# Four-layer graph network: layer 0 attention as one block of 64 units, and the slice softmax of two feed-forwards two steps ahead

## The diff under test

In the attention, the loop and its blocks go. One block holds all 64 units; q, k, v, the turned weights and the output have two buffers, and TensorE works in the order product of unit u - 1, transposes of unit u, one piece of a later step's projections, scores of unit u + 2. LayerNorm runs two steps ahead. VectorE takes over the copy of the right half of the turned weights.

```diff
+    UNITS = STEPS * G4
-        def body(i, s, other):
-            with nc.Block() as block:
+        with nc.Block() as block:
+            @block.tensor
...
+                for u in range(UNITS):
+                    n, t = u // G4, u % G4
+                    if u:
+                        attended(u - 1)
+                    turned(u)
+                    if t == 0 and n + 1 < STEPS:
+                        key(n + 1)
+                    if t == 1 and n + 1 < STEPS:
+                        value(n + 1)
+                    if u + 2 < UNITS:
+                        scores(u + 2)
+                    if t == 2 and n + 2 < STEPS:
+                        turn(n + 2)
+                    if t == 3 and n + 2 < STEPS:
+                        query(n + 2)
...
+                def attended(u):
+                    pe.wait_ge(s["lead_read"], 4 * (n + 1))
+                    for half in (1, 0):
+                        pe.wait_ge(s["pT_right" if half else "pT_left"], u + 1)
...
+            @block.scalar
+                for u in range(UNITS):
+                    if u + 1 < UNITS:
+                        exponentials(u + 1)
+                    left(u)
...
+            @block.vector
+                for u in range(UNITS):
+                    if t == 0 and n + 2 < STEPS:
+                        stats(n + 2)
+                    if t == 1 and n + 2 < STEPS:
+                        scaled(n + 2)
+                    if u:
+                        added(u - 1)
+                    right(u)
+                    inverse(u)
+                    if t == 0 and n + 1 < STEPS:
+                        key(n + 1)
+                    if u + 2 < UNITS:
+                        masked(u + 2)
```

```diff
 def slices_turn_tensor(core, pe, s, n):
     if n:
-        pe.wait_ge(s["st_ready"], n)
+        pe.wait_ge(s["xnT_ready"], n)
+    if n >= 2:
+        pe.wait_ge(s["st_ready"], n - 1)
 def token_sums_tensor(core, pe, s, a, n, b):
     pe.wait_ge(s["sw_ready"], G4 * n + NT * (b + 1))
+    pe.wait_ge(s["exp_done"], G4 * (n + 1) - b)
 def slice_tokens_tensor(core, pe, s, a, n):
+    if n + 1 < STEPS:
+        pe.wait_ge(s["xnT_ready"], n + 2)
# layer 1, scalar
                     heads(i)
+                    if n < STEPS:
+                        token_sums_scalar(core, act, s, a, n, 0)
                     attention(i, 0)
                     attention(i, 1)
+                    if n < STEPS:
+                        token_sums_scalar(core, act, s, a, n, 1)
+                        turned_weights_scalar(core, act, s, a, n, 0)
# layer 0, scalar
+                    if m < STEPS:
+                        exponentials_scalar(core, act, s, a, m, 0)
                     act.wait_ge(s["yg_ready"], i + 1)
                     nc.scalar.activation(yv[:, 3, :], yv[:, 2, :], ACT.Square, accum_out=ms[:, 0:1])\
                         .then_inc(s["ms_ready"], 1)
+                    if m < STEPS:
+                        exponentials_scalar(core, act, s, a, m, 1)
# layer 0, vector
                     projected_copy(core, dve, nc.vector.tensor_copy, s, a, i, 1, P_BANKS)
+                    if m < STEPS:
+                        largest_vector(core, dve, s, a, m, 3)
+                        normalise_vector(core, dve, s, a, m, 2)
                     returned_vector(core, dve, s, a, i, OUT_BANK)
+                    if m < STEPS:
+                        normalise_vector(core, dve, s, a, m, 3)
# layer 0, tensor
-                    pe.wait_ge(s["z_half"], i + 1)
-                        last = nc.tensor.matmul(PS[:, 7, 0:H8], xc[:, k, :], fcd[:, k, :],
+                        last = nc.tensor.matmul(PS[:, 6, N:N + H8], xc[:, k, :], fcd[:, k, :],
```

More of the change, by code:

```diff
@@ L797, in attended, with first_half @@
                     last.then_inc(s["os_psum"], 1)
+                def first_half(m):
+                    for t in range(G4):
+                        logits_tensor(core, pe, s, a, m, t)
                 slices_turn_tensor(core, pe, s, 0)
-                for t in range(G4):
-                    logits_tensor(core, pe, s, a, 0, t)
+                first_half(0)
+                slices_turn_tensor(core, pe, s, 1)
                 for b in range(PAIR):
@@ L860, in _ @@
                     turned_weights_scalar(core, act, s, a, 0, t)
-                slices_turn_scalar(core, act, s, 1)
+                for t in range(G4):
+                    exponentials_scalar(core, act, s, a, 1, t)
                 for i in range(STEPS):
-                    n = i + 1
-                    more = n < STEPS
+                    n, m = i + 1, i + 2
                     act.wait_ge(s["stT_psum"], i + 1)
@@ L881, in _ @@
                         .then_inc(s["attnT_ready"], 1)
-                    if more:
-                        token_sums_scalar(core, act, s, a, n, 1)
+                    if n < STEPS:
+                        for t in range(1, G4):
+                            turned_weights_scalar(core, act, s, a, n, t)
                     act.wait_ge(s["os_psum"], i + 1)
```

589 lines of the change are left out of this document (313 added, 276 removed).

## The program it belongs to

```
# layer 0, graph part: attention with 4 heads of 32, masked by the adjacency
scores = einsum('bhid,bhjd->bhij', q, k) / sqrt(32) + mask
out = einsum('bhij,bhjd->bhid', softmax(scores), v)

# feed-forward of layers 0 and 1: every node is spread over 64 slices in each of 8 heads
sw = softmax((xm @ W_slice.T + b_slice) / temp, axis=-1)
snorm = sw.sum(2)
st = einsum('bhnc,bhng->bhgc', fx, sw) / (snorm + 1e-05)[..., None]
ot = _hydra(st, ...)      # layer 0: convolution, two-way scan, gate, RMS norm, projection
                          # layer 1: attention among the 64 slice tokens
out = einsum('bhgc,bhng->bhnc', ot, sw)
out = out @ out_w.T + out_b
```

## Where the time went without the edit

| | us |
|---|---|
| median of three runs | 6423.12 (6405.51 to 6426.92) |
| the profiled execution's own time | 6437.63 |
| its span, first to last instruction | 6435.8 |
| attention of layer 0, first projection to last add | 641.1 |
| feed-forward of layer 0, fifteen steps | 871.9 |
| feed-forward of layer 1, fifteen steps | 559.8 |

### Profiler output for the unedited kernel

One profiled execution on the slowest core, in us unless ns is written; L12 is line 12 of the kernel. 1 busy time (PEld: TensorE's weight loads), 2 busy tenths in 40 slices (PEclk: granted clock), 3 DMA queues, 4 the chain that ended last, 5 costly groups with the idle time before them and its releaser, 6 DMA issues. The chain is left out here.

```text
span 6435.8 us, 86738 instructions
## 1 busy us (share of the span) xinstructions
PE 4624.3 (72%) x25942; PEld 3503.7 (54%) x25942; DVE 3872.6 (60%) x18520; ACT 1898.3 (29%) x4853; POOL 726.0 (11%) x957
## 2 busy tenths in 40 slices
PE   5777588888767776999888888888886010268585
PEld 4666366566544544888666666656564010146464
DVE  3333455555335554454788878878787999635223
ACT  2333233333224443455222222233232000012132
POOL 0000000000100000000111101100001000027332
PEclk6555688888888887999899999999898555699798
DMA  1000000000000001000000000000000000001355
GB/s 31 0 0 0 29 1 1 1 1 1 2 8 1 1 1 42 1 1 1 1 1 1 1 1 1 1 2 1 1 1 1 0 1 1 2 8 49 116 169 185
DMA packets 84797, 107.19 MB, mean 17 GB/s; under 512 B 13064, under 2 KB 64912, under 8 KB 84368
## 3 DMA queue, kind: packets, MB, share of 16 engines
q1 hardware_dynamic: 75152, 82.89, 4.3%
q0 software_dynamic: 9216, 19.19, 0.8%
HBM read 78.68 MB, written 23.37 MB: 16 GB/s over the span
## 5 line engine op out<-in xcount | busy, mean ns | idle before, releaser
L1945 PE MATMUL PS<-xnT,l2f_w 128*128 128x512 f32 x1024 | 555.7, 669 | 0.0
L1950 PE MATMUL PS<-l2f_w,l2f_hT 128*128 128x128 f32 x4096 | 537.7, 288 | 7.0 <-DVE l2f_acc L2101 7.0
L2019 ACT ACTIVATE l2f_hT<-PS,l2f_b 128x512 f32<-128x512 f32 x512 | 351.0, 686 | 565.2 <-PE PS L1945 544.7
L1950 PEld LDWEIGHTS PS<-l2f_w,l2f_hT 128*128 128x128 f32 x4096 | 498.3, 200 | 7.4 <-issue 7.4
L2900 POOL TENSOR_TENSOR hh_scalars<-hh_scalars,hh_half 128x1 f32<-128x1 f32 x256 | 169.8, 663 | 1457.5 <-DVE hh_scalars L2911 1457.5
L1654 PE MATMUL PS<-l2g_hT,l2g_wih 128*128 128x128 f32 (+3 forms) x1152 | 304.7, 417 | 12.0 <-DVE l2g_hT L1790 12.0
L1945 PEld LDWEIGHTS PS<-xnT,l2f_w 128*128 128x128 f32 x1024 | 191.5, 208 | 139.5 <-issue 139.5
L301 PE MATMUL PS<-l0g_v,l0g_pT 128*128 128x32 f32 x1024 | 223.4, 393 | 47.6 <-issue 35.1
L301 PEld LDWEIGHTS PS<-l0g_v,l0g_pT 128*128 128x128 f32 x1024 | 216.8, 322 | 71.0 <-issue 71.0
L1654 PEld LDWEIGHTS PS<-l2g_hT,l2g_wih 128*128 128x128 f32 x1152 | 220.4, 199 | 62.3 <-DVE l2g_hT L1790 20.1
L1710 ACT ACTIVATE l2g_gates<-PS,l2g_bias 128x128 f32<-128x128 f32 (+3 forms) x576 | 202.0, 423 | 157.7 <-PE PS L1660 120.0
(11 more groups left out here) (682 smaller groups left out, 11270.5 us busy)
## 6 DMA issues: line engine op xcount, KB each, us to landing
l3f_pk<-L_ffn_pack_dram SPq DMA_DIRECT2D x71, 580.0 KB, 3.9
l3f_xs<-routed_rows SPq DMA_DIRECT2D x71, 132.0 KB, 2.2
l3f_yb<-routed_y SPq DMA_DIRECT2D x32, 256.0 KB, 4.3
l2f_w<-L_ffn_W_dram SPq DMA_DIRECT2D x16, 256.0 KB
out_dram<-x_resident SPq DMA_DIRECT2D x16, 256.0 KB, 4.5
l0f_inw<-L_ffn_hy_in_w_T_dram SPq DMA_DIRECT2D x1, 2336.0 KB, 8.8
routed_y<-l3f_y,l3f_slot POOLq DMA_INDIRECT x142, 3.5
routed_rows<-l3f_rows,l3f_at POOLq DMA_INDIRECT x128, 2.3
```

The source lines that it names most:

```text
L1945: nc.tensor.matmul(PS[:, 2 + k, :], w1[:, e, k * PT:(k + 1) * PT], core.xnT[:, :], start=True, stop=True).then_inc(s["h_psum"], 1)
L1950: last = nc.tensor.matmul(PS[:, e_bank(e), t * PT:(t + 1) * PT], hT[:, e % 2, k, t * PT:(t + 1) * PT], w2[:, e, k, :], start=(k == 0), sto ...
L2019: nc.scalar.activation(hT[:, e % 2, k, :], PS[:, 2 + k, :], ACT.Gelu, bias=b1[:, e, k:k + 1]).then_inc(s["gelu_done"], 1)
```

## Expected

TensorE, often at a low clock, was taken to come nearest to filling the edited stages. From 6437.6 us, attention -237, layer 0 feed-forward +50 and layer 1 -40 gave 6210.6, or 6196 at the median; range 6085 to 6340.

## On the chip

The edit saved 4.1% of the run time.

The changed kernel takes 6157.86 us (median of 4 runs, 6152.5 to 6166.3), the kernel before 6425.02 on the same chip: a ratio of 0.9589, 95% interval 0.9562 to 0.9615. The forecast, 6196, is 0.6% above it. The profiled executions have spans of 6435.8 and 6151.3 us, 284.5 apart, which is 17 more than the 267.2 between the medians.

| stage (us) | before | after | change | forecast |
|---|---|---|---|---|
| attention of layer 0, first projection to last add | 641.1 | 308.1 | -333 | -237 |
| feed-forward of layer 0, its first product to the first of layer 1's graph stage | 1000.9 | 1091.8 | +91 | +50 |
| feed-forward of layer 1, its first product to its last | 641.2 | 590.6 | -51 | -40 |
| all behind it (one semaphore clear added) | 3933.6 | 3943.8 | +10 | 0 |

The account below looks back on a forecast made before the run.

Parts of the forecast that it names:

- rival A: Layer 0 attention at the high clock level throughout: stage 318 us, 86 less than forecast, total 6110; chance 0.13.
- in the first two units of each step TensorE waits about a microsecond for `right`: Layer 0 attention: TensorE waits about a microsecond for VectorE's right-half copy ahead of the product, letting the clock fall.
- 18.7 us of VectorE's time a step: Layer 0 attention: VectorE's present 15.3 us, plus 2.8 for four copies and four waits of 0.15.
- the 0.4 of the work: Layer 0 attention: share put at the low clock level, 0.4 x 32.9 + 0.6 x 19.5 = 24.9 us a step.
- my mean of two levels: Layer 0 attention: clock changes level within every step, averaging near the middle of 0.57 and 0.86; stage 404 us.
- 11.7 of waits: Layer 0 feed-forward, each step: TensorE waits of 3.5, 3.8 and 3.0 us, and 1.4 in short ones.
- 8.0 for slow products: Layer 0 feed-forward, each step: low-clock products behind waits, 5.8 us for L1169 and L1184 together, 2.2 for the streams.
- wait (1): Feed-forward, transposes of the next x wait behind the last normalisation: 3.0 us a step in layer 0, 4.4 in layer 1.
- the second softmax ahead of the loop: Layer 0 feed-forward lead-in: serial, +14 us, with the last but one step losing 6.
- B: Layer 0 attention stays at the low clock level, TensorE-bound: stage 538 us, total 6324; chance 0.15.
- C: Feed-forward waits cost no clock: steps of 53 and 30.6 us, total 6035; chance 0.07.
- D: Waits keep both feed-forward loops at the low clock level: steps of 81 and 46 us, total 6650; chance 0.03.

Follow-up runs that it names:

- attention_waits: Changed kernel plus a 1024-column VectorE fill ahead of the right-half copy in the first two units of each attention step: 6220.9 us, ratio 0.9697.
- copies_scalar: Changed kernel with both halves of the attention's turned weights copied by ScalarE, the right one first: 6190.5 us, ratio 0.9643.
- combined_turn: Changed kernel, feed-forward reordered: next x turned later, streams' second half before gate projection, gated output's square and normalisation earlier, layer 1 slice tokens earlier: 5826.9 us, 0.9088.
- scan_filled: Changed kernel plus twelve unread identity transposes on TensorE where it waits ahead of the scan in layer 0's feed-forward: 6121.3 us, ratio 0.9535.
- streams_first: Changed kernel with the streams' second half ahead of the gate's projection and x copied before z in layer 0's feed-forward: 6028.4 us, ratio 0.9391.
- turn_later: Changed kernel with the next normalised x transposed and copied behind each feed-forward step's own first products, layer 1's scaling behind the key copy: 6039.6 us, ratio 0.9423.
- attention_alone: Kernel before with only the new layer 0 attention and the added semaphore clear, both feed-forward loops as before: 6092.1 us, ratio 0.9501.
- attention_stalled: Changed kernel plus two 8192-column VectorE fills ahead of the right-half copy in attention units 20 and 40: 6165.6 us, ratio 0.9600.
- l0_ffn_before: Changed kernel with layer 0's feed-forward and its helpers put back as before: 6042.5 us, ratio 0.9440.

## Afterwards

### Why the prediction was right, and where it was wrong

**The total.** That it lies 0.6% from the forecast is in part luck. The profiled executions differ by 57 us more than the forecast's 227: the attention gave 96 more, layer 1 another 11, layer 0 took 41 back and the code behind 10. The medians then differ by 17 less than the profiled executions.

**Attention: the size was wrong by 96 us; what came in this stage was rival A, to which it gave 0.13.** The costs at the high level held: 17.7 us of TensorE's work a step against 17.3 measured, and A's 318 for the stage against 308. The step that failed is "in the first two units of each step TensorE waits about a microsecond for `right`". It came from 18.7 us of VectorE's time a step: 15.3 of busy time before, 2.8 for four copies and 0.6 for four waits. Measured are 16.9 (270.48 / 16), the copies included. Those waits have shrunk from 10.0 us over the stage to 2.2. VectorE's instructions also overlap more at their ends: their lengths (count times mean of each group) sum to 301.7 us in 270.5 of busy time, before to 265.4 in 244.6. And some of the LayerNorm now lies ahead of the stage. So one wait of 0.53 is left in a step, not two of a microsecond, and without them little is left of the 0.4 of the work that the forecast put at the low level. That such waits let the clock fall in part of a step did hold: attention_waits brings VectorE to 18.8 us a step (300.49 / 16), the forecast's 18.7, and took 380.7, where the forecast for that case was 404.

The Trainium skill ("TensorE: Matmul & The Clock Gate", section "Loop structure matters more than you think") says that copying results out by another engine does not break the warmth of the matmuls; that rule was nearer to the 308 us than my mean of two levels. The trace agrees where the copies come in time (0.98 over 59 units). In attention_waits (0.81) and copies_scalar (0.87) the level falls behind waits of 0.9 to 1.8 us for the copies.

**Feed-forward of layer 0: the mechanism right, the price of the clock too small.** A step was forecast as 41.5 of work at the high level, 11.7 of waits and 8.0 for slow products, 61; it is 63.8. The waits are 11.6 (4.2, 3.8, 2.3 and 1.3 where I had 3.5, 3.8, 3.0 and 1.4). The 41.5 is close: 42.7 in combined_turn at a clock of 0.98. Of the 52.2 that TensorE is busy, that leaves 9.5 for slow products, where 8.0 were forecast. By the busy time of each group, a thirteenth of the changed kernel's less a thirteenth of combined_turn's, the scan loses 3.2 and the streams 2.2, as I had them; L1295 loses 1.6 where I gave 2.6; the step that failed is to end the list with "the streams behind wait (1) I give 2.2 more". The transposes and logits behind the scan, the gated output's and x's own transposes, to which I gave nothing, lose 2.4 (1.0, 0.6, 0.4 and 0.4), and the work at the high level is 1.2 longer. Fourteen steps of 5.6 are +78 where I had +42; the second softmax ahead of the loop, less what the last steps save, is the other 13 (forecast 8). scan_filled and streams_first show that the slow products come from the wait ahead of them: with 2.19 of it left the scan takes 5.67, with 0.69 it takes 3.76.

**Feed-forward of layer 1: near in its sum.** It is 33.6 a step against 34.1, with waits of 4.2 and 2.0 against 4.4 and 2.4 and slow products of 2.9 (27.3 less combined_turn's 24.4) against 3.5; the work at the high level is 24.4 where 23.3 were forecast, which these differences offset. In naming the cause of the waits it was incomplete: it put the first down to VectorE's normalisation and scaling alone, but turn_later shows ScalarE's copy of the slice tokens as late, 2.61 us, behind the last exponentials. ScalarE's timeline of that run has the copy right behind them:

```profile
1918.66 1.74 ACT L667 ACTIVATE l1f_sw<-PS,l1f_mx 128x64 f32<-128x64 f32 x8 [1.33 <-DVE l1f_mx L658]
1920.25 0.65 ACT L975 ACTIVATE l1f_stT<-PS 128x512 f32<-128x512 f32 x1
```

The Trainium skill ("PSUM — Partial Sum Buffer", section "Engine vs sequencer instructions") calls ScalarE's queue strictly first in, first out; these rows agree, the copy having been ready since the transposes ended at 1918.3.

**The other rivals.** B (all low) is out at a clock of 0.98; its sum also had a slip, as 641 less 538 is 103 and not 109. C is out by scan_filled, D by loops at 0.80 and 0.90. That semaphore clears cost nothing held within the scatter: attention_alone, which has the added one, lies at the sum.

### What to carry to other kernels

Price a new order in both of TensorE's levels, and when a wait hangs on another engine, do not carry that engine's busy time and short waits over from an order in which it stood idle: here that made 18.7 us of 16.9. Look first at what stands *ahead* of the late instruction in its own queue: moving instructions past work that did not need them, at five places, took the feed-forward steps from 63.8 to 46.9 and from 33.6 to 27.2 us with the same work. When a wait is removed, read the trace again before the next edit: three times here it turned up one instruction further on.

### What was not expected of the hardware

The clock came back late: behind the first stall of attention_stalled it stayed at 0.50 for 14 us in which TensorE was busy without a gap, behind the second, the same edit twenty units later, for 7.0 (262.1 to 269.1). The same code settles into several step lengths: the old feed-forward of layer 0, in l0_ffn_before, has steps of 54.6, 57.2 and 59.3 us in one execution, with TensorE busy for 45.0, 48.0 and 51.6 of them at clocks of 0.94, 0.88 and 0.83. What decides which one comes was not tried.
